# A four-layer network on one core: in the third layer's attention, the first query block's score products take 128 keys and not 256

## What was changed

In block 0 of the scores, the moving operand (the keys) and the destination in PSUM go from 256 to 128 columns; block 1 keeps 256. The number of matmuls, their stationary operands, waits and signals stay.

```diff
                         for h in range(4):
                             at, bank = (h % 2) * SEQ, 3 + 2 * tb + h // 2
-                            o = PS[:, bank, at:at + SEQ]
-                            mm(o, QKL[:, h, t], QKH[:, 4, :], start=False, stop=False, skip_group_check=True)
-                            mm(o, QKH[:, h, t], QKL[:, 4, :], start=False, stop=False, skip_group_check=True)
-                            last = mm(o, QKH[:, h, t], QKH[:, 4, :], start=False, stop=True, skip_group_check=True)
+                            seen = (tb + 1) * P
+                            o = PS[:, bank, at:at + seen]
+                            mm(o, QKL[:, h, t], QKH[:, 4, 0:seen], start=False, stop=False, skip_group_check=True)
+                            mm(o, QKH[:, h, t], QKL[:, 4, 0:seen], start=False, stop=False, skip_group_check=True)
+                            last = mm(o, QKH[:, h, t], QKH[:, 4, 0:seen], start=False, stop=True, skip_group_check=True)
                         last.then_inc(e2["sc"], 1)
```

## What the kernel has to compute

```python
qkv = jnp.einsum('bsh,oh->bso', hidden_states, Wqkv)
...
xq = _apply_rope(xq, cos, sin)
xk = _apply_rope(xk, cos, sin)
xk = jnp.repeat(xk, groups, axis=2)
xv = jnp.repeat(xv, groups, axis=2)
scores = jnp.einsum('bqhd,bkhd->bhqk', xq, xk) * scale
causal = jnp.tril(jnp.ones((s, s), dtype=bool))
scores = jnp.where(causal[None, None, :, :], scores, jnp.float32(-1e+30))
probs = jax.nn.softmax(scores, axis=-1)
out = jnp.einsum('bhqk,bkhd->bqhd', probs, xv)
...
attn_output = jnp.einsum('bsd,hd->bsh', out, Wo)
```

## The kernel as it stood

| | |
|---|---|
| median of three runs | 1525.61 us (1525.4 to 1527.39) |
| the profiled execution: its own time, its span | 1527.51 us, 1525.5 us |
| TensorE busy (matmuls) | 1391.6 us, 91% |
| VectorE busy | 1046.1 us, 69% |
| ScalarE busy | 735.5 us, 48% |
| GpSimd busy | 433.2 us, 28% |
| third layer's score matmuls, first and last start | 676.4 us, 1330.1 us |
| granted TensorE clock from 680 to 1330 us | 1.00 of full speed |

### One profiled run, no edit

One profiled execution on the slowest core, in us unless ns is written; L12 is line 12 of the kernel. 1 busy time (PEld: TensorE's weight loads), 2 busy tenths in 40 slices (PEclk: granted clock), 3 DMA queues, 4 the chain that ended last, 5 costly groups with the idle time before them and its releaser, 6 DMA issues.

```text
span 1525.5 us, 26083 instructions
## 1 busy us (share of the span) xinstructions
PE 1391.6 (91%) x9252; PEld 1202.8 (79%) x9252; DVE 1046.1 (69%) x2049; ACT 735.5 (48%) x1996; POOL 433.2 (28%) x328
## 2 busy tenths in 40 slices
PE   3889999899999696989999999999999999948998
PEld 2777777667777584879898999899998999837887
DVE  6688778959999644456676666676666766763554
ACT  3777777622222222336556565556555665522332
POOL 5100000122222641324343442414343443224000
PEclk9999999989999897799999999999999999979999
DMA  6101020212230001111212120010212120010000
GB/s 207 29 2 29 1 71 2 84 63 102 105 117 0 21 0 35 45 35 28 70 29 69 28 69 27 21 48 28 69 28 69 28 69 28 0 63 7 15 14 28
DMA packets 39687, 67.92 MB, mean 45 GB/s; under 512 B 4940, under 2 KB 13799, under 8 KB 39618
## 3 DMA queue, kind: packets, MB, share of 16 engines
q1 hardware_dynamic: 37522, 65.69, 13.7%
q10 hardware_dynamic: 2096, 1.33, 0.3%
HBM read 60.68 MB, written 2.13 MB: 41 GB/s over the span
## 4 chain that ended last, share of the span: by engine, by line
PE 71%; issue 9%; DVE 8%; ACT 6%; POOL 4%; DMA 1%; SPq 0%; POOLq 0%; DVEq 0%; ACTq 0%
PE PS L347 18%; PE PS L349 17%; PE PS L348 17%; PE PS L1833 2%; PE PS L1482 2%; PE PS L1820 2%; PE PS L1819 2%; PE PS L1818 2%; POOL E_sw L546 1%; DVE ln_xn L937 1%; ACT A_p L694 1%; POOL A_sw L479 1%; PE PS L1522 1%; ACT A_pT L598 1%; PE PS L1426 1%
## 5 line engine op out<-in xcount | busy, mean ns | idle before, releaser
L347 PE MATMUL PS<-XNH,E_WL 128*128 128x256 f32 x768 | 215.8, 281 | 6.6 <-POOL E_WL L462 5.8
L349 PE MATMUL PS<-XNH,E_WH 128*128 128x256 f32 x768 | 214.8, 280 | 0.0
L348 PE MATMUL PS<-XNL,E_WH 128*128 128x256 f32 x768 | 214.3, 279 | 0.0
L546 POOL TENSOR_TENSOR E_sw<-E_sw,rope2s 128x1024 f32<-128x1024 f32 x64 | 105.0, 1641 | 267.6 <-ACT E_sw L598 267.6
L1259 DVE TENSOR_REDUCE E_nb<-PS 128x4 f32<-128x512 f32 x64 | 61.3, 958 | 163.4 <-PE PS L1820 163.4
L347 PEld LDWEIGHTS PS<-XNH,E_WL 128*128 128x128 f32 x768 | 144.5, 188 | 11.0 <-POOL E_WL L462 8.8
L348 PEld LDWEIGHTS PS<-XNL,E_WH 128*128 128x128 f32 x768 | 144.5, 188 | 1.0
L349 PEld LDWEIGHTS PS<-XNH,E_WH 128*128 128x128 f32 x768 | 144.2, 188 | 0.0
L462 POOL TENSOR_TENSOR E_WL<-raw,E_WH 128x512 fp32r<-128x512 f32 x80 | 102.7, 1313 | 131.9 <-ACT E_WH L598 131.9
L598 ACT ACTIVATE E_sw<-PS 64x256 f32<-64x256 f32 (+1 forms) x128 | 89.4, 699 | 104.6 <-PE PS L349 103.1
L808 ACT ACTIVATE E_p<-PS,E_nb 128x128 f32<-128x128 f32 (+1 forms) x256 | 104.2, 420 | 35.4 <-DVE E_nb L1259 35.4
(11 more groups left out here) (269 smaller groups left out, 4113.3 us busy)
## 6 DMA issues: line engine op xcount, KB each, us to landing
raw<-in_w SPq DMA_DIRECT2D x104, 256.0 KB, 2.9
words<-in_words SPq DMA_DIRECT2D x11, 768.0 KB, 4.2
wo<-in_wo SPq DMA_DIRECT2D x32, 256.0 KB, 3.9
zb<-z_scratch SPq DMA_DIRECT2D x11, 384.0 KB, 4.8
scb<-in_scales SPq DMA_DIRECT2D x11, 384.0 KB, 5.6
X<-in_x SPq DMA_DIRECT2D x8, 256.0 KB, 5.6
SGH<-XNH SPq DMA_DIRECT2D x8, 256.0 KB, 2.7
SGL<-XNL SPq DMA_DIRECT2D x8, 256.0 KB, 2.8
```

The lines of the kernel that those rows point to most:

```text
L347: nc.tensor.matmul(o, sl, mh, start=first, stop=False, **shared)
L348: nc.tensor.matmul(o, sh, ml, start=False, stop=False, **shared)
L349: return nc.tensor.matmul(o, sh, mh, start=False, stop=last, **shared)
L546: nc.gpsimd.tensor_tensor(E_sw[:, heads, :], E_sw[:, heads, :], rope2s[:, :].unsqueeze(1).broadcast_to([P, heads.stop - heads.start, SEQ]) ...
```

## Forecast, written ahead of the run

The prediction took TensorE to bound the stretch: 384 narrowed matmuls saving 0.006 to 0.010 us each give about 3 us, so likeliest 1522.6 us, a gain of 3.0 us, with 8 in 10 between 1520.0 and 1526.5 us.

## Measured

New time over old: 0.9983, so close to no change.

The kernel after takes 1524.45 us (median of 22 runs, 1520.84 to 1528.5), the kernel before, run beside it, 1526.44 us (22 runs, 1524.44 to 1530.99). The ratio is 0.9983 with a 95% interval from 0.9976 to 0.999: a gain of 2.6 us (1526.44 x 0.0017), between 1.5 and 3.7 us. (The two medians are only 2.0 us apart, the two means 2.5.) The gain is real and small, and its interval holds both less and more than 0.2%.

The account below looks back on a forecast made before the run.

Parts of the forecast that it names:

- TensorE bounds the stretch: From 1000 to 1330 us TensorE is busy 325.16 of 330 us, so issue it saves shortens the path to the end.
- a load of 128 stationary columns sets a floor of 0.11 us: Block 0's score matmuls: each still loads 128 stationary columns, about 0.11 us, so halving moving columns does not halve 0.120 us.
- The saving of a matmul is 6 to 10 ns: Block 0's scores: 0.006 to 0.010 us saved per matmul, 384 times, 2.3 to 3.8 us, about 3 us.
- The strongest way to a slower kernel: Block 0's scores: fp32r at four cycles a column under 256 columns, 36 us more, about 1561 us; slower by over 0.2%: 0.10.
- A half-rate form of it: Follow-up runs' rival for block 0's scores: fp32r under 256 columns takes two cycles a column, 0.107 us for 128 columns.
- VectorE's maxima start earlier: Block 0's maxima on VectorE start 0.1 us earlier in a slot, which nobody waits for.
- The chances: Whole kernel: faster by over 0.2% 0.42, within 0.2% 0.48, slower by over 0.2% 0.10.

## Looking back

### Why the prediction was right

**The measured gain is 2.6 us (1.5 to 3.7), and its main cause is that each of 384 score matmuls takes 0.112 us of TensorE's issue in place of 0.120.** It was forecast as 3.0 us, 1522.6 us in all; measured were 1524.45 us beside 1526.44 us of before. A slot's 24 score matmuls took 2.84 us before and 2.74 us after, in each of 32 slots.

- *TensorE bounds the stretch, so what it saves is saved at the end.* Right. From 1000 to 1330 us TensorE is busy 325.16 us before and 325.17 us after, its waits in the third layer's scores are unchanged at 12.8 us, and the stretch from the first to the last of the mask matmuls, which stand ahead of each slot's scores, went from 651.4 to 648.4 us. Narrowing block 1 as well, which doubles the narrowed matmuls, took 6.2 us off it.

- *Half the columns save only a fifteenth of a matmul, because a load of 128 stationary columns sets a floor of 0.11 us.* Right, and this was the step on which everything hung: if the cost went with the moving columns alone, the change would have been worth half of 0.120 us, 384 times, 23 us. The spacing was 0.112 us with 64 moving columns and with 128, and 0.111 with 192; with 128 moving and 64 stationary columns it was 0.060, and the kernel took 1507.76 us, 19.2 us less than before. (Half the stationary columns are half the output partitions too, and no run parts these.) The Trainium skill's page "TensorE: Matmul & The Clock Gate", section "LDWEIGHTS (loading the stationary operand)", states that a load takes its number of columns over 1.2 in ns; by that rule, an estimate, 128 columns are 107 ns and 64 are 53. At full clock the traces agree within 7 ns, with starts 0.112 and 0.060 us apart. At half clock they do not: there matmuls with 128 stationary columns came 0.214 us apart, and the measurement decides.

- *The saving of a matmul is 6 to 10 ns.* Right: 8.1 ns by the stretch (3.0 us over 372 matmuls in 31 slots), 8.3 ns with both blocks narrowed. The forecast took it from a float32 product of 24 columns, whose records come 0.11 us apart at full clock. That this holds for fp32r was an inference, and the spacing of 0.112 us in the kernel after, the same with 64 columns, bears it out.

- *The strongest way to a slower kernel: fp32r loses its rate under 256 columns, 0.21 us a matmul and 1561 us in all.* It did not happen: 128 columns of fp32r, on 128 rows, cost 0.112 us. A half-rate form of it, which for 128 columns gives 0.107 us and so can't be told from the floor by the change itself, fell too: 192 columns would have cost 0.16 us and cost 0.111.

- *VectorE's maxima start earlier, and nobody waits for them.* Wrong as said, and without weight here: ScalarE's exponentials do wait for the maxima, by the page of the profile 35.4 us in all before and 31.9 us after. But ScalarE is not the bound, and TensorE's waits are the same in both kernels, so that none of these 3.5 us reached the end.

- *The chances, 0.42 for over 0.2% and 0.48 for within.* The ratio 0.9983 lies within 0.2%, with an interval that reaches past it. The absolute time came out 1.9 us above the forecast, of which 0.8 us is that the kernel before, over 22 runs, is at 1526.44 us and not at 1525.61. The other 1.0 us is that the two medians are 2.0 us apart and not 3.0; the means are 2.5 apart.

### What to carry to other kernels

Before narrowing a matmul's moving operand, find the spacing of matmuls that have few columns and the same stationary shape: that is the floor. Here, at full clock, any width from 64 to 192 columns costs 0.11 us and 256 cost 0.12, so leaving out half of the columns is worth 7%; reducing the stationary columns or the number of matmuls is what would pay. To measure a gain of a few microseconds in a long kernel, take the distance between two unchanged instructions around the edit, and know its spread (1 us here) before reading it. Better still, time the changed row itself in every pass: here its 32 copies agreed within 0.01 us at full clock.

### What the runs showed of the hardware

- At 2.4 GHz, 256 further moving columns cost 0.11 us: matmuls of 512 came 0.23 us apart, those of 256 came 0.12. That puts the streaming of 256 columns at about 0.11 us, an estimate, no more than the 0.112 us of the floor. Yet they cost 0.120 us in the scores, so a matmul near the floor costs more than the longer of its two parts. What the 8 ns are, which are the whole gain, no run here shows.
- At 1.2 GHz (granted clock 0.50) matmuls with 128 stationary columns came 0.214 us apart, with 128 moving columns as with 256. The floor goes with the clock, and the 8 ns are gone there.
- What the first interval of a narrower row gained, the switch back to 256 columns gave back but for 0.01 us: behind the mask matmuls the first interval was 0.20 us with 256 columns, 0.17 with 192, 0.14 with 128 and 0.11 with 64, and at the switch it was 0.14, 0.17 and 0.20 us for 192, 128 and 64 columns, in place of 0.12.
- The granted TensorE clock in one and the same stretch (299 to 330 us) was 0.79 in one execution and 0.94 in another of the same code, and moved what follows by about 2 us.
